# Attention kernel: PV done for two groups of keys at a time, with 16 tiles of probabilities instead of 8

## The chip, the cores and the metric

The kernel runs on one core of one Trainium2 chip. The metric is the device time of one execution in microseconds (us); the median of three runs stands for the kernel. Engines are named as in the profile: PE is TensorE's matmuls, PEld its weight loads, PEldq its sequencer, DVE VectorE, ACT ScalarE, POOL GpSimd, SP SyncE.

## The reference

A transformer layer on 4 sequences of 2048 tokens with 256 features: attention with 16 heads of 16 features and a linear position bias, then a feed-forward part with FP4-quantised operands, each followed by residual and layer norm. The change touches the attention alone:

```python
q = split_heads(inputs @ Wq + bq)
k = split_heads(inputs @ Wk + bk)
v = split_heads(inputs @ Wv + bv)
scores = jnp.einsum('bhqd,bhkd->bhqk', q, k) * scale + bias[None]
attn = jax.nn.softmax(scores, axis=-1)
ctx = jnp.einsum('bhqk,bhkd->bhqd', attn, v)
```

## The kernel before, in words

Three blocks run one after the other: projections, attention, feed-forward. The attention block makes 64 steps. A step is one batch entry, four heads (`HG`) and 512 queries (`QC`), against all 2048 keys in 16 groups (`KT`) of 128 keys. A tick is one head of one group, so a step has 64 ticks. The loop over steps is unrolled by two (`j` is 0 or 1), with a branch back (L436) after each second step.

For each tick PE does one score matmul (L629) into one of three PSUM banks, the ring (`ring`); ACT takes the exponential of the bank into a tile of `probs` (L703). The biggest score of each query must be known before its exponentials, so the same PE stream also computes scores a second time, one step ahead, for the row maxima. A max slot is two matmuls (L544) into one of two PSUM tensors of 1024 columns (`max_bank`), which DVE reduces in one instruction (L714). There are two slots in a group, behind its first and third tick. PV (L560, `pv_group`) multiplies a group's four probability tiles with the values; the four heads use four strips of 32 columns of the array and add up in `pv_bank` over the 16 groups.

All order on an engine is the order in which the program is written; engines meet through semaphores. These waits matter here:

- A score matmul waits until the exponential three places back in the ring has read its bank (`ring_free`). Twice in a step other work takes a place in the ring: the context's transposes (L623) ahead of tick 10 and the transposes of the maxima (L553) ahead of tick 55.
- Slot n of the maxima waits until slot n-2 is reduced: `pe.wait_ge(mslot, slots_done + (SLOTS + slot - 1))`, then `max_slot`. The reduction of a slot waits for its second matmul.
- PV of group g-1 stands behind the four scores of group g, and waits for the exponentials of group g-1. PV of a step's last group stands behind group 0 of the next step; then ACT copies the sum out (`copy_ctx`, L683) between ticks 3 and 4.
- The exponentials of group g wait for PV of group g-2, since `probs` has two groups of tiles.

In the loop most waits stand against a register's value, so PE's sequencer executes them itself, ahead of the matmul that it then issues.

Of the kernel before, what the change touches and what calls it, by code (L numbers as in the profile page):

```python
# [22 lines left out]
P = 128  # L23
HG = 4
NG = H // HG
UNITS = B * NG
QC = 512
STEPS = UNITS * (S // QC)
KT = S // P
# [14 lines left out]
TICKS = HG * KT  # L44
# [3 lines left out]
MAXT_TICK = HG * 13 + 3  # L48
MAX_GROUPS = 13
EARLY = PER_GROUP * (KT - MAX_GROUPS)  # L50


def ring_order():
# [13 lines left out]
RING_AT = {what: n for n, what in enumerate(RING)}  # L67
# [301 lines left out]
def attend_block(nc, io, keep, scratch):  # L369
# [3 lines left out]
    with ExitStack() as ctx:  # L373
        sb = lambda n, s, d=f32: ctx.enter_context(nc.sbuf_tensor(n, s, d))
# [2 lines left out]
        qst = sb("q_stack", [K_ALL, 2 * ROW], bf16)  # L377
        kst = sb("k_stack", [K_ALL, 2 * ROW], bf16)
        vb = [sb(f"v_step{j}", [P, KT, HG, 32]) for j in range(2)]
        probs = sb("probs", [P, 2 * HG, QC])  # L380
        ctxT = sb("ctxT", [P, QC])
        ctxn = sb("ctxn", [P, QT, HG * D])
        rden = sb("rden", [P, QT, HG])
# [5 lines left out]
        ring = [ps(f"ring{i}", [P, QC]) for i in range(3)]  # L389
# [52 lines left out]
        with nc.Block() as block:  # L442
# [95 lines left out]
            def _(pe):  # L538
# [18 lines left out]
                def pv_group(exps, step, j, g):  # L557
                    pe.wait_ge(exped, exps + HG * (g + 1))
                    for h in range(HG):
                        mm = nc.tensor.matmul(pvbank[32 * h:32 * h + 32, :], vb[j][:, g, h, :],  # L560
                                              probs[:, (HG * g + h) % (2 * HG), :], start=g == 0, stop=g == KT - 1)
                    mm.then_inc(pv, 1)

                def ring_free(n, step, exps, first):
# [28 lines left out]
                def step_body(it, j, first, last):  # L593
                    def value(i, number, most):


                        if j == 0 or isinstance(it, int):
                            held_values[i] = held(pe, regs[i], number(), most)
                        return held_values[i]

                    step = value(0, lambda: 2 * it, STEPS) + j
                    exps = value(1, lambda: 2 * TICKS * it, TICKS * STEPS) + TICKS * j
                    keys = value(2, lambda: keys_at(it), ROW)
                    queries = value(3, lambda: queries_at(it), ROW + 2 * QC) + QC * j

                    pe.get_value_cache().nocache = True
                    pe.wait_ge(m_rows, 16 * (step + 1))
                    no_second = isinstance(it, int) and it == LAST
                    for g in range(KT):
                        if g == MAX_GROUPS and not no_second and not (isinstance(it, int) and unit(it + 1) == 0):  # L610
                            pe.wait_ge(loaded, loads)
                        for h in range(HG):
                            t = HG * g + h
                            if t == MAXT_TICK and not last:
                                n = RING_AT["maxt", 0]
                                ring_free(n, step, exps, first)
                                max_transposes(step + 1, n % 3)
                            if t == CTX_TICK and not first:
                                n = RING_AT["ctx", 0]
                                ring_free(n, step, exps, first)  # L620
                                pe.wait_ge(ctx_copied, step)
                                for i in range(QT):
                                    mm = nc.tensor.transpose(ring[n % 3][:, i * P:(i + 1) * P],  # L623
                                                             ctxT[:, i * P:(i + 1) * P], keep["ident"][:])
                                mm.then_inc(ctx_tr, 1)
                            n = RING_AT["score", t]
                            if not (last and RING[n - 3][0] == "maxt"):
                                ring_free(n, step, exps, first)
                            nc.tensor.matmul(ring[n % 3][:], kst[0:K_ALL, bass.ds(keys + (h * S + g * P), P)],  # L629
                                             qst[0:K_ALL, bass.ds(queries + h * S, QC)],  # L630
                                             start=True, stop=True).then_inc(score, 1)
                            if t == 0:
                                slots_done = value(4, lambda: 2 * SLOTS * it, SLOTS * STEPS) + SLOTS * j
                                if j == 0:

                                    keys1, queries1 = keys, queries + QC
                                else:
                                    keys1, queries1 = held_values[5], held_values[6]
                            elif t == 1:
                                pe.wait_ge(ones_ready, step + 1)  # L640
                            elif t == 3:
                                pe.wait_ge(v_ready, step + 1)
                            elif t == HG * 4 + 1:

                                keys2 = value(5, lambda: keys_at(it + 1), ROW)
                            elif t == HG * 4 + 3:
                                queries2 = value(6, lambda: queries_at(it + 1), ROW + 2 * QC) + QC * j
                            elif t == HG * 5 + 1:
                                loads = value(7, lambda: UNIT_LOADS * unit(it + 1), UNIT_LOADS * UNITS * 2)
                            if h % 2 == 0:  # L650
                                slot = EARLY + PER_GROUP * g + h // 2
                                if slot < SLOTS and not last:
                                    pe.wait_ge(mslot, slots_done + (SLOTS + slot - 1))
                                    max_slot(queries1, keys1, slot)
                                elif slot >= SLOTS and not no_second:
                                    pe.wait_ge(mslot, slots_done + (SLOTS + slot - 1))
                                    max_slot(queries2, keys2, slot - SLOTS)
                        if g:
                            if g == 1 and not first:
                                pe.wait_ge(ctx_copied, step)  # L660
                            pv_group(exps, step, j, g - 1)
                        elif not first:
                            pv_group(exps - TICKS, step, 1 - j, KT - 1)
                    pe.get_value_cache().nocache = False

                over_steps(pe, step_body)
                pv_group(TICKS * (STEPS - 1), STEPS - 1, 1, KT - 1)
                n = RING_AT["ctx", 0]
                pe.wait_ge(exped, TICKS * STEPS)
                pe.wait_ge(ctx_copied, STEPS)  # L670
# [4 lines left out]
            @block.scalar  # L675
            def _(act):
                def evacuate_max(step):
                    act.wait_ge(m_tr, step + 1)
                    nc.scalar.copy(mrows[:], ring[RING_AT["maxt", 0] % 3][:].bitcast(bf16)[0:2 * HG, 0:QC]).then_inc(m_evac, 1)  # L679

                def copy_ctx(step):
                    act.wait_ge(pv, KT * (step + 1))
                    nc.scalar.copy(ctxT[:], pvbank[:]).then_inc(ctx_copied, 1)  # L683

                evacuate_max(0)

                regs = registers(act, "act_base", 3)

                def step_body(it, j, first, last):
                    step = held(act, regs[0], 2 * it + j, STEPS)  # L690
                    scores = held(act, regs[1], TICKS * (2 * it + j), TICKS * STEPS)
                    groups = held(act, regs[2], KT * (2 * it + j), KT * STEPS)
                    act.get_value_cache().nocache = True
                    for t in range(TICKS):
                        g = t // HG
                        if t % HG == 0 and not (first and g < 2):
                            act.wait_ge(pv, groups + (g - 1))
                        if t == HG and not first:
                            copy_ctx(step - 1)
                        if t == MAXT_TICK and not last:  # L700
                            evacuate_max(step + 1)
                        act.wait_ge(score, scores + (t + 1))
                        nc.scalar.activation(probs[:, t % (2 * HG), :], ring[RING_AT["score", t] % 3][:],  # L703
                                             ACT.Exp).then_inc(exped, 1)
                    act.get_value_cache().nocache = False

                over_steps(act, step_body)
                copy_ctx(STEPS - 1)

# [503 lines left out]
```

## Time and profile before

| | |
|---|---|
| runs | 3905.83 us median of three (3905.31 to 3905.91) |
| span of the profiled execution | 3905.1 us |
| PE busy | 3808.7 us (98%) |
| PE weight loads | 1463.7 us (37%) |
| DVE busy | 3244.6 us (83%) |
| ACT busy | 2649.0 us (68%) |
| score matmuls of the attention | from 252.6 to 3207.3 us |

The span is the profiled execution from its first to its last instruction. Busy time counts each moment in which at least one instruction of the engine was recorded; a matmul's record is longer than the distance to the next one, since they overlap in the array. The attention takes about three quarters of the span, and its pattern repeats with each group of keys.

### The profile page before, as it was taken

The numbers are of one execution on the slowest core, as the hardware profiler recorded it, in microseconds if no ns is written. First come the engines' busy times: TensorE is split into PE (matmuls) and PEld (weight loads), VectorE is DVE, ScalarE is ACT, GpSimd is POOL, SyncE is SP. The second block draws the span as 40 slices with busy tenths as digits, with TensorE's granted clock in tenths as the row PEclk, the third lists the DMA queues.
The fourth block names the chain that finished last, engine by engine and source line by source line (L and its number), as shares of the span: only waits on it lengthen the run. The fifth ranks groups of instructions, "written<-read, shape, count | busy, mean of one in ns | idle before, by whom it ended". The sixth has DMA issues, their size and how long they took to land. (4 is left out here: it accounts for less than half of the span.)

```text
span 3905.1 us, 77352 instructions
## 1 busy us (share of the span) xinstructions
PE 3808.7 (98%) x20140; PEld 1463.7 (37%) x20140; DVE 3244.6 (83%) x3936; ACT 2649.0 (68%) x4945; POOL 564.7 (14%) x843
## 2 busy tenths in 40 slices
PE   9889999999999999999999999999999989999998
PEld 5513333333333333333333333333333326666665
DVE  7778888888888888888888888888888838999997
ACT  5537777777777777777777777777777773333333
POOL 0000000000000000000000000000000006777776
PEclk9969999999999999999999999999999999999999
DMA  7730202020202011120202020202020001111110
GB/s 204 186 56 4 37 3 37 3 36 3 36 3 36 9 30 25 15 36 3 36 3 36 3 36 4 36 3 36 3 36 3 3 20 34 40 36 40 36 40 21
DMA packets 103373, 123.90 MB, mean 32 GB/s; under 512 B 42604, under 2 KB 95492, under 8 KB 100252
## 3 DMA queue, kind: packets, MB, share of 16 engines
q1 hardware_dynamic: 103334, 123.41, 15.8%
q8 instruction: 21, 0.34, 0.0%
q14 instruction: 18, 0.15, 0.0%
HBM read 80.91 MB, written 41.94 MB: 31 GB/s over the span
## 5 line engine op out<-in xcount | busy, mean ns | idle before, releaser
L714 DVE TENSOR_REDUCE slot_max<-max_bank 128x1 f32<-128x1024 f32 x2048 | 2416.7, 1219 | 488.9 <-PE max_bank L544 488.8
L703 ACT ACTIVATE probs<-ring 128x512 f32<-128x512 f32 x4096 | 2235.6, 598 | 646.1 <-PE ring L629 590.2
L629 PE MATMUL ring<-q_stack,k_stack 104*128 (+1 forms) x4096 | 1408.5, 382 | 6.5 <-ACT probs L703 6.1
L544 PE MATMUL max_bank<-k_stack,q_stack 102*128 (+1 forms) x4096 | 1238.6, 383 | 26.4 <-DMA k_stack<-k_parts 21.0
L560 PE MATMUL pv_bank<-probs,v_step 128*32 128x512 f32 x8192 | 1091.0, 605 | 0.1
L629 PEld LDWEIGHTS ring<-q_stack,k_stack 104*128 (+1 forms) x4096 | 392.6, 96 | 1248.0 <-issue 843.5
L544 PEld LDWEIGHTS max_bank<-k_stack,q_stack 102*128 (+1 forms) x4096 | 398.2, 98 | 416.2 <-DVE slot_max L714 37.1
L525 POOL TENSOR_TENSOR v_step<-ones 128x64 f32<-128x64 f32 x64 | 19.3, 302 | 2855.0 <-PE pv_bank L560 2854.9
L935 PE MATMUL gu_bank<-gate_up_T,xqT 128*128 128x352 f32 x1024 | 332.4, 468 | 23.1 <-ACT xqT L1027 23.0
L560 PEld LDWEIGHTS pv_bank<-probs,v_step 128*32 128x32 f32 x8192 | 161.1, 108 | 401.6 <-ACT probs L703 365.8
L935 PEld LDWEIGHTS gu_bank<-gate_up_T,xqT 128*128 128x128 f32 x1024 | 186.3, 191 | 129.9 <-ACT xqT L1027 46.9
L1008 PE MATMUL d_bank<-down_T,hqT 128*128 128x256 f32 (+1 forms) x768 | 190.8, 390 | 1.4 <-ACT hqT L1037 0.8
L1058 ACT ACTIVATE out_tile<-z,nbias,rstd 128x256 f32<-128x256 f32 x64 | 38.4, 600 | 208.8 <-POOL nbias L919 208.8
L1008 PEld LDWEIGHTS d_bank<-down_T,hqT 128*128 128x128 f32 (+1 forms) x768 | 141.7, 191 | 50.3 <-issue 21.3
L1037 ACT COPY hqT<-h_bank 128x384 f32<-128x384 f32 x64 | 30.6, 478 | 180.1 <-PE h_bank L985 180.1
L885 POOL TENSOR_TENSOR h_small<-h,rs_tie 128x704 f32<-128x704 f32 x64 | 99.9, 1561 | 6.1 <-POOL rs_tie L895 2.1
L885 POOL TENSOR_TENSOR hq<-h_small,h_scale 128x704 f32<-128x704 f32 x64 | 88.7, 1386 | 3.9 <-DVE h_small L133 3.9
L679 ACT COPY max_rows<-ring 8x512 bf16<-8x512 bf16 x64 | 36.5, 570 | 60.7 <-PE ring L553 60.7
L128 DVE SCALAR_TENSOR_TENSOR h_big<-h_c,h_small 128x704 f32<-128x704 f32 x64 | 75.7, 1182 | 0.1
L882 POOL TENSOR_TENSOR rstd<-var_eps,minus_half 128x1 f32<-128x1 f32 x128 | 72.2, 564 | 10.0
L969 PE MATMUL o_bank<-wo,cT 128*128 128x256 f32 x256 | 69.4, 396 | 0.5 <-DVE y L1135 0.5
L880 POOL TENSOR_TENSOR var_eps<-mean_var,eps 128x1 f32<-128x1 f32 x128 | 64.0, 500 | 19.5 <-DVE mean_var L1126 11.6
(102 smaller groups left out, 2073.0 us busy)
## 6 DMA issues: line engine op xcount, KB each, us to landing
k_stack<-k_parts SPq DMA_DIRECT2D x96, 256.0 KB
q_parts<-parts_q SPq DMA_DIRECT2D x64, 192.0 KB, 2.9
k_parts<-parts_k SPq DMA_DIRECT2D x64, 192.0 KB, 3.1
q_stack<-q_parts SPq DMA_DIRECT2D x15, 768.0 KB
xT<-in_xT SPq DMA_DIRECT2D x16, 512.0 KB, 3.7
context<-ctxn SPq DMA_DIRECT2D x64, 128.0 KB, 2.0
ctx_in<-context SPq DMA_DIRECT2D x64, 128.0 KB, 2.0
x_in<-in_x SPq DMA_DIRECT2D x64, 128.0 KB, 2.1
```

Of the source, the lines that this page charges most:

```text
L128: self.nc.vector.scalar_tensor_tensor(self.big, self.c, 1.5, self.small, mybir.AluOpType.max, mybir.AluOpType.add).then_inc(self.done[6], 1)
L544: mm = nc.tensor.matmul(mbank[n % 2][:, i * 512:(i + 1) * 512], qst[0:K_MAX, bass.ds(b + (h * S + qt * P), P)], kst[0:K_MAX, bass.ds(kb + ...
L560: mm = nc.tensor.matmul(pvbank[32 * h:32 * h + 32, :], vb[j][:, g, h, :], probs[:, (HG * g + h) % (2 * HG), :], start=g == 0, stop=g == KT ...
L629: nc.tensor.matmul(ring[n % 3][:], kst[0:K_ALL, bass.ds(keys + (h * S + g * P), P)], qst[0:K_ALL, bass.ds(queries + h * S, QC)], start=Tru ...
L703: nc.scalar.activation(probs[:, t % (2 * HG), :], ring[RING_AT["score", t] % 3][:], ACT.Exp).then_inc(exped, 1)
L714: nc.vector.tensor_reduce(smax[:, n:n + 1], mbank[n % 2][:], axis=AX.X, op=ALU.max).then_inc(mslot, 1)
L880: nc.gpsimd.tensor_tensor(ve[i][:], mv[i][:, 1:2], eps[:], ALU.add).then_inc(s[f"ve{i + 1}"], 1)
L882: nc.gpsimd.tensor_tensor(rstd[i][:], ve[i][:], mhalf[:], ALU.pow).then_inc(s[f"rstd{i + 1}"], 1)
L885: return nc.gpsimd.tensor_tensor(out[:].rearrange("p (b w) -> p b w", w=16), q[:].rearrange("p (b w) -> p b w", w=16), sc[:].unsqueeze(2). ...
L935: mm = nc.tensor.matmul(G[:, 2 * which + half, 0:F // 2], xqT[:, k * P:(k + 1) * P], keep["gu"][:, k, which, half * 352:half * 352 + 352], ...
L969: mm = nc.tensor.matmul(OB[:, 0:E], cT[:, k * P:(k + 1) * P], wo[:, k, :], start=k == 0, stop=k == 1)
L1008: mm = nc.tensor.matmul(DB[:, 0:E], hqT[0:w, k * P:(k + 1) * P], keep["down"][0:w, k, :], start=k == 0, stop=k == HT - 1)
```

## The change

`PV_GROUPS` is 2. After the scores of each even group g, PE now does PV of groups g-2 and g-1, one right behind the other, and none after odd groups. At group 0 these are groups 14 and 15 of the step before. `probs` holds four groups of tiles (`HELD * HG` is 16 tiles), and the exponentials wait for PV once in two groups.

```diff
+PV_GROUPS = 2
+HELD = 2 * PV_GROUPS
...
-        probs = sb("probs", [P, 2 * HG, QC])
+        probs = sb("probs", [P, HELD * HG, QC])
...
-                                              probs[:, (HG * g + h) % (2 * HG), :], start=g == 0, stop=g == KT - 1)
+                                              probs[:, (HG * g + h) % (HELD * HG), :], start=g == 0, stop=g == KT - 1)
...
-                        if g:
-                            if g == 1 and not first:
-                                pe.wait_ge(ctx_copied, step)
-                            pv_group(exps, step, j, g - 1)
-                        elif not first:
-                            pv_group(exps - TICKS, step, 1 - j, KT - 1)
+                        if g % PV_GROUPS == 0:
+                            for back in range(PV_GROUPS, 0, -1):
+                                if g:
+                                    if g == back and not first:
+                                        pe.wait_ge(ctx_copied, step)
+                                    pv_group(exps, step, j, g - back)
+                                elif not first:
+                                    pv_group(exps - TICKS, step, 1 - j, KT - back)
...
-                pv_group(TICKS * (STEPS - 1), STEPS - 1, 1, KT - 1)
+                for back in range(PV_GROUPS, 0, -1):
+                    pv_group(TICKS * (STEPS - 1), STEPS - 1, 1, KT - back)
...
-                        if t % HG == 0 and not (first and g < 2):
-                            act.wait_ge(pv, groups + (g - 1))
+                        if t % (PV_GROUPS * HG) == 0 and not (first and g < HELD):
+                            act.wait_ge(pv, groups + (g - PV_GROUPS))
...
-                        nc.scalar.activation(probs[:, t % (2 * HG), :], ring[RING_AT["score", t] % 3][:],
+                        nc.scalar.activation(probs[:, t % (HELD * HG), :], ring[RING_AT["score", t] % 3][:],
```

The lines behind the new constants stand two further down in the changed kernel: its scores are L631, its max slots L546, its PV L562, its branch back L438.

On PE, in the middle of a step, the kernel before has one PV (its first matmul and the three others) between the fourth score of a group and the first of the next:

```order
L629 MATMUL ring<-q_stack,k_stack 128x512 [waits exp_done]
L560 MATMUL pv_bank<-probs,v_step 32x512 [waits exp_done]
L560 MATMUL pv_bank<-probs,v_step 32x512 x3
L629 MATMUL ring<-q_stack,k_stack 128x512 [waits exp_done]
L544 MATMUL max_bank<-k_stack,q_stack 128x512 [waits slot_max_done]
L544 MATMUL max_bank<-k_stack,q_stack 128x512
L629 MATMUL ring<-q_stack,k_stack 128x512 [waits exp_done] x2
L544 MATMUL max_bank<-k_stack,q_stack 128x512 [waits slot_max_done]
L544 MATMUL max_bank<-k_stack,q_stack 128x512
L629 MATMUL ring<-q_stack,k_stack 128x512 [waits exp_done]
```

The changed kernel has at the same place two PVs, and behind them the scores and max slots of two groups without one:

```order
L562 MATMUL pv_bank<-probs,v_step 32x512 [waits exp_done]
L562 MATMUL pv_bank<-probs,v_step 32x512 x3
L562 MATMUL pv_bank<-probs,v_step 32x512 [waits exp_done]
L562 MATMUL pv_bank<-probs,v_step 32x512 x3
L631 MATMUL ring<-q_stack,k_stack 128x512 [waits exp_done]
L546 MATMUL max_bank<-k_stack,q_stack 128x512 [waits slot_max_done]
L546 MATMUL max_bank<-k_stack,q_stack 128x512
L631 MATMUL ring<-q_stack,k_stack 128x512 [waits exp_done] x2
L546 MATMUL max_bank<-k_stack,q_stack 128x512 [waits slot_max_done]
L546 MATMUL max_bank<-k_stack,q_stack 128x512
L631 MATMUL ring<-q_stack,k_stack 128x512 [waits exp_done] x2
L546 MATMUL max_bank<-k_stack,q_stack 128x512 [waits slot_max_done]
```

Four max slots now stand between one PV and the next, where there were two. The second place is the branch back to the next two steps. Before, PE has a PV ahead of it:

```order
L629 MATMUL ring<-q_stack,k_stack 128x512
L558 REGISTER_ALU
L560 MATMUL pv_bank<-probs,v_step 32x512 [waits exp_done]
L560 MATMUL pv_bank<-probs,v_step 32x512 x3
L436 REGISTER_ALU
L436 COMPARE_AND_BRANCH
```

After the change, the branch follows on the last score of group 15 directly:

```order
L574 REGISTER_ALU
L631 ISA [waits exp_done]
L631 MATMUL ring<-q_stack,k_stack 128x512
L438 REGISTER_ALU
L438 COMPARE_AND_BRANCH
```

The PV of that place moved behind the scores of group 0 of the next step.

## Rows read from the trace of the kernel before

**Rows 1.** The page, parts 1 and 2: PE's busy time, and its clock in 40 slices.

```profile
PE 3808.7 (98%) x20140; PEld 1463.7 (37%) x20140; DVE 3244.6 (83%) x3936; ACT 2649.0 (68%) x4945; POOL 564.7 (14%) x843
...
PEclk9969999999999999999999999999999999999999
```

**Rows 2.** Timeline, one group: start us, us, engine line op names xcount [idle before <-releaser].

```profile
1501.98 1.07 PE L560 MATMUL pv_bank<-probs,v_step 128*32 128x512 f32 x8
1502.97 0.10 PEld L629 LDWEIGHTS ring<-q_stack,k_stack 104*128 x1 [0.84 <-issue]
1502.97 0.39 PE L629 MATMUL ring<-q_stack,k_stack 104*128 x1
...
1503.20 0.60 PE L544 MATMUL max_bank<-k_stack,q_stack 102*128 x2
1503.40 2.23 ACT L703 ACTIVATE probs<-ring 128x512 f32<-128x512 f32 x4 [0.61 <-PE ring L629]
1503.42 0.31 PEld L629 LDWEIGHTS ring<-q_stack,k_stack 104*128 x2
1503.64 0.60 PE L629 MATMUL ring<-q_stack,k_stack 104*128 x2
1503.84 2.35 DVE L714 TENSOR_REDUCE slot_max<-max_bank 128x1 f32<-128x1024 f32 x2 [0.48 <-PE max_bank L544]
...
1504.07 0.59 PE L544 MATMUL max_bank<-k_stack,q_stack 102*128 x2
...
1504.50 0.38 PE L629 MATMUL ring<-q_stack,k_stack 104*128 x1
...
1504.81 0.64 PE L560 MATMUL pv_bank<-probs,v_step 128*32 128x512 f32 x4
```

**Rows 3.** Groups of 1500 to 1700 us: busy us, mean ns | idle before.

```profile
L714 DVE TENSOR_REDUCE slot_max<-max_bank 128x1 f32<-128x1024 f32 x139 | 164.1, 1219 | 31.5 <-PE max_bank L544 31.5
L703 ACT ACTIVATE probs<-ring 128x512 f32<-128x512 f32 x276 | 150.8, 599 | 42.9 <-PE ring L629 38.9
```

**Rows 4.** Timeline, the opening, where PE does max slots alone.

```profile
209.41 4.71 DVE L714 TENSOR_REDUCE slot_max<-max_bank 128x1 f32<-128x1024 f32 x4
...
210.69 2.17 PE L544 MATMUL max_bank<-k_stack,q_stack 102*128 102x512 bf16 x4 [0.18 <-DVE slot_max L714]
```

**Rows 5.** Timeline, group 1 of a step: exponentials, and a score's weight load behind them.

```profile
2015.71 1.58 ACT L703 ACTIVATE probs<-ring 128x512 f32<-128x512 f32 x3
...
2016.47 0.10 PEld L629 LDWEIGHTS ring<-q_stack,k_stack 104*128 x1 [0.27 <-issue]
```

**Rows 6.** Timeline of PE at a branch back: last score before it, first after it.

```profile
2010.79 0.38 PE L629 MATMUL ring<-q_stack,k_stack 104*128 x1
...
2012.10 0.39 PE L629 MATMUL ring<-q_stack,k_stack 104*128 x1
```

**Rows 7.** The same place by line: PE's sequencer, ns min/median/max, first and last start.

```profile
L436 PEldq ALU_OP  x1: 32/32/32, 2010.6 to 2010.6; - x1
...
L429 PEldq FUSED_REGOPS  x3: 88/110/143, 2011.3 to 2012.0; - x3
```

**Rows 8.** Timeline of PE around the context's transposes.

```profile
1509.53 0.60 PE L623 MATMUL ring<-ident,ctxT 128*128 128x128 f32 x4
1509.96 0.38 PE L629 MATMUL ring<-q_stack,k_stack 104*128 x1
```

**Rows 9.** Timeline around the transposes of the maxima.

```profile
2004.27 0.60 PE L544 MATMUL max_bank<-k_stack,q_stack 102*128 x2
...
2005.11 0.10 PEld L629 LDWEIGHTS ring<-q_stack,k_stack 104*128 x1
```

**Rows 10.** ACT's copy of the maxima, once in a step, from 1500 to 1700 us.

```profile
L679 ACT COPY max_rows<-ring x4: 570/570/570, 1542.3 to 1681.2; 8x512 bf16<-8x512 bf16 x4
```

**Rows 11.** Timeline, the last step, which has no max slots.

```profile
3165.68 0.82 PE L629 MATMUL ring<-q_stack,k_stack 104*128 104x512 bf16 x3
...
3168.14 0.82 PE L629 MATMUL ring<-q_stack,k_stack 104*128 104x512 bf16 x3
```

## The prediction

> **What bounds the kernel now.** I read the page first: PE is busy 98% of the span, and at full clock in nearly every slice [rows 1]. Busy time proves little here, because a matmul's record (0.38 us) is longer than its distance to the next one, so I took distances between starts from the timeline of one group [rows 2]. PV starts at 1501.98 and again at 1504.81: a group is 2.83 us, two are 5.67 (half a rounding unit added). In it PE goes from the first score (1502.97) to the fourth (1504.50) in 1.53 us, seven distances of 0.218. From the fourth score to PV it is 0.31, and from PV to the next score 0.99. A distance of 0.218 holds between scores and max matmuls alike, so nothing inside the group waits: PE's array sets the pace. DVE and ACT sit idle until PE has something for them, 0.48 and 0.61 us in each group [rows 2, 3]. DVE is the closer of the two: two reductions take 2.35 of 2.83 us.
>
> PV loses time at both of its ends. Its first half is one batch of four matmuls that end 0.64 after the first start, the second half ends at 1.07, and a matmul takes 0.61 and 0.59 in them, so the halves start about 0.455 apart. Going in costs 0.31 where 0.218 is the pace, coming out 0.54 (0.99 less 0.455) where 0.455 is. That is 0.09 each time, and it is what joining two PVs can save.
>
> **The change part by part.** I follow one pair of groups on PE, from its first score s0 at time 0: s0, m0 (two matmuls), s1, s2, m1, s3, s4, m2, s5, s6, m3, s7, then two PVs.
>
> Array alone. Fifteen distances of 0.218 are 3.27. PV follows after 0.31. The PVs have four halves, so three distances of 0.455 and one of 0.54, 1.905 together. The pair is 5.49 against 5.67: a gain of 0.18. The price of the one thing that the trace does not show, a PV started right behind another with nothing to wait for, lies between a half's distance (0.455) and the cost of a normal way out and in (0.54 + 0.09 = 0.63). I take 0.455, since the next weights are of the same shape and go into the same strips as those between the halves.
>
> The maxima. This is where it goes wrong. m0 starts at 0.23, DVE starts its reduction r0 at 0.87 (1503.84 less 1502.97, both before and after the change). Two reductions take 2.35 with 1.22 for one, so r1 starts 1.14 later: 2.01. The reductions end at 2.08 and 3.22. From the end of a record to the matmul that waited for it I take 0.17: where the wait is in the sequencer, an exponential that began at 2015.71 and took 0.60 let a weight load start at 2016.47, 0.16 later [rows 3, 5]; where it is not, the opening shows PE idle for 0.18 in its turn with DVE [rows 4]. m2 needs r0 and m3 needs r1. On pace alone m2 would start at 9 distances (1.96) and m3 at 13 (2.83). With the waits m2 starts at 2.25, and m3 at 3.39, not at 3.12. Before, one of PV's 1.0 us stood between m1 and m2, and the wait was met long before. Behind m3 stand its second matmul and s7 (two distances, 3.83), then PV at 4.14, and the pair ends at 6.04. So a pair loses 0.55 in waits, gives 0.18 of it back, and is 0.37 us longer. DVE is idle through both PVs: r2 and r3 end at about 5.5, and the two banks can hold no more work for it.
>
> Five of a step's eight pairs are of this plain kind: 5 x 0.37 = 1.85 us a step. The others:
> - Groups 1 and 2. The context's transposes add 0.43 before [rows 8]. Now they lie in the stretch that waits, but the ring is also shorter by one place, so that score 8 waits for exponential 5 and score 11 for exponential 9; in the same bookkeeping, with exponentials 0.60 long, 0.49 apart (1.58 for three) [rows 5], m3 starts at 3.62 and the pair ends at 6.28. Before it was 6.10: +0.18.
> - Groups 13 and 14. The transposes of the maxima cost 0.41 before: 2004.27 to 2005.11 is 0.84, less two distances [rows 9]. Now they are partly swallowed. Score 58 waits for exponential 55, which stands behind ACT's copy of 0.57 [rows 10]. The pair ends at 6.17 against 6.08: +0.09.
> - Group 15 and the next step's group 0. At a branch back (every second step) PE's sequencer starts the branch at 2010.6 and the next score's load is at 2012.10, 1.5 us, all of it beside a PV before [rows 6, 7]. That cover is gone, as the second place of the change's order shows. The sequencer can begin at 1.2, when s3 is issued after its wait for exponential 0, so s4 starts at 2.7 instead of 1.84, and the slower issue behind it leaves the pair at 6.54. Without a branch it is 6.04. The mean of 6.29 is 0.54 above before, where a boundary already cost about 0.08.
>
> The sum is 2.66 us a step. Check on before: eight pairs of 5.67, 0.43, 0.41 and 0.08 are 46.28; the trace has (1681.2 - 1542.3) / 3 = 46.3 [rows 10]. With 62 such steps it is 165 us.
>
> The first step, with three groups ahead of its first PV, and the last, which has no max slots, I take at 3 us each. In the last a group takes 2.46 [rows 11], set by the ring's wait for exponentials; two groups without a PV between them wait for the fourth to seventh, which I estimate at 5.3 against 4.92 a pair, eight times. Projections and feed-forward don't change. The doubled buffer costs nothing by itself: the exponentials' wait for PV was met before (ACT waits for scores [rows 2]), and a pair of PVs reads tiles three groups before they are written again. SP's and POOL's work keeps its place; both wait on counts reached once a step or less.
>
> The sum is 3905.1 (the span, 0.7 below the median) + 171 + 0.7 = 4077 us.
>
> **The rivals.**
> - The second PV doesn't follow closely (0.63 instead of 0.455, the other bound). Each pair is 0.18 longer, about 510 pairs, 92 us: 4169 at the far end, and 4123 if only half of it is lost. For it: nothing in the trace has two PVs in free flow. Against it: score weights load while an earlier matmul runs (1503.42, during the max matmuls) [rows 2], so the array takes new weights beside work. The Trainium skill, "TensorE: Matmul & The Clock Gate", Part 3, "What overlaps and what doesn't", says that weight loads overlap with matmuls in flight only when their row group differs. All PV tiles use all rows, so by it the second PV would pay its way in, as at the half-way rival; the row of 1503.42, an overlap with the same rows, speaks against it. Chance 0.14.
> - Faster. The waits for the maxima don't bind, and a pair takes the array's 5.49: 512 x 0.18 = 93 us less, 3813. It needs m3 at 2.83 on a reduction r1 that is done by 2.66. With r0 begun at 0.87 that leaves 1.79 for two reductions that take 2.35. It turns from slower to faster when the waits cost under 0.18 of the 0.55. The only thing for it is that PE's matmul ends are modelled, so that DVE's data could in truth be there earlier; but its start is measured. Chance 0.06.
> - Half of the stall. PE and DVE shift against each other, for instance when a late m3 leaves r3 running so that m0 of the next pair starts ahead of it, and the pair loses 0.2 rather than 0.37: 4077 less 0.17 x 310, about 4000 with the branches hidden as well. Against it: DVE is idle when each pair begins, so nothing carries over. Chance 0.10.
> - The ring or the sequencer adds more than I have, on pairs where I count on the DVE alone: above 4170. Chance 0.04.
>
> **How the numbers follow.** My forecast, 4035 to 4120 by an error of 0.1 us a pair either way, has 0.66. The range 3985 to 4165 leaves out the fast case and the ends of the others. A change under 0.2% (8 us) is about what a measurement of this kernel can't tell from none; it would need waits and saving to cancel. Of the half stall's 0.10 I give 0.03 to that and 0.01 to faster, so faster is 0.07, same 0.03, and slower 0.90 (0.66, 0.14, 0.04 and the remaining 0.06).
>
> **What would show it.** Timeline of one pair in the middle of a step: two PVs whose first starts are 0.91 apart; a score 1.0 behind the second; then DVE's four reductions, m2 about 0.3 and m3 about 0.3 late, with the wait put down to DVE; a pair of 6.04. DVE idle about 1.4 us in each pair in one piece. In the list of waits, PE's max slots on DVE should rise to well over 100 us. At a branch back, 1.2 to 1.3 us between the last score and the first. Wrong would be: m3 at full pace behind s6 (then the fast rival), or PVs 1.1 apart (the first rival).

## The result and the profile after

The changed kernel takes 4055.98 us (median of 4 runs, 4055.07 to 4056.69), the kernel before 3905.87 on the same chip: 1.0385 times as long, 95% interval 1.0372 to 1.0397. The profiled execution has a span of 4054.9 us, 149.8 more than before. I had said 4077, between 3985 and 4165.

The page after, parts 1 and 5, in the groups that answer to [rows 1, 3]:

```profile
PE 3894.5 (96%) x20140; PEld 1543.1 (38%) x20140; DVE 3211.0 (79%) x3936; ACT 2610.2 (64%) x4945; POOL 564.6 (14%) x843
...
L719 DVE TENSOR_REDUCE slot_max<-max_bank 128x1 f32<-128x1024 f32 x2048 | 2377.9, 1217 | 672.1 <-PE max_bank L546 672.0
```

The work is the same to the instruction. PE is busy for 86 us more, though it does nothing more, and DVE idles 183 us more than the 488.9 us that it had before. Busy time shows little more than half of the loss (86 of 150). The lines on the scores show that all of it is in the attention: the first and the last score lie 3106.3 us apart (252.4 to 3358.7), and lay 2954.7 apart before (252.6 to 3207.3), 151.6 more.

```profile
L631 PE MATMUL ring<-q_stack,k_stack x4096: 376/381/634, 252.4 to 3358.7; 104*128 x182, 104*128 104x512 bf16 x14
```

One plain pair of groups after the change, from the timeline, answers to [rows 2]:

```profile
1499.97 0.16 PEld L562 LDWEIGHTS pv_bank<-probs,v_step 128*32 128x32 f32 x8 [0.23 <-issue]
1499.98 1.92 PE L562 MATMUL pv_bank<-probs,v_step 128*32 128x512 f32 x16
1500.43 0.13 PEld L562 LDWEIGHTS pv_bank<-probs,v_step 128*32 128x32 f32 x4 [0.30 <-issue]
1500.86 0.13 PEld L562 LDWEIGHTS pv_bank<-probs,v_step 128*32 128x32 f32 x4 [0.30 <-issue]
...
1501.83 0.39 PE L631 MATMUL ring<-q_stack,k_stack 104*128 x1
...
1502.06 0.60 PE L546 MATMUL max_bank<-k_stack,q_stack 102*128 x2
...
1502.69 4.62 DVE L719 TENSOR_REDUCE slot_max<-max_bank 128x1 f32<-128x1024 f32 x4 [1.38 <-PE max_bank L546]
...
1503.36 0.70 PE L631 MATMUL ring<-q_stack,k_stack 104*128 x2
...
1504.09 0.60 PE L546 MATMUL max_bank<-k_stack,q_stack 102*128 x2
...
1504.53 0.60 PE L631 MATMUL ring<-q_stack,k_stack 104*128 x2
...
1505.22 0.60 PE L546 MATMUL max_bank<-k_stack,q_stack 102*128 x2
...
1505.97 1.92 PE L562 MATMUL pv_bank<-probs,v_step 128*32 128x512 f32 x16
```

The names are the prediction's: s0 to s7 are the pair's scores, m0 to m3 its max slots. With s0 at 0 (1501.83), the third slot m2 starts at 2.26 and the fourth, m3, at 3.39, within a hundredth of where the prediction had them (2.25 and 3.39). DVE starts at 0.86, works through four reductions without a gap and then stands still for 1.38 us. The pair is 5.99 us (1499.98 to 1505.97), against 5.67 before.

The joined PVs take 1.85 us from their start to the next score (1499.98 to 1501.83), not 1.905. The weight loads show the halves: 0.45 for the first, 0.43 for the next (1500.43, 1500.86). So joining saves 0.23 us in a pair, not 0.18: 0.14 where PE leaves PV (once instead of twice) and 0.09 where it enters. The waits cost 0.55, a net loss of 0.32.

The list of waits labels them in a way that I hadn't foreseen (engine line waited for: us in total, times, longest us). First three lines after the change, then the one on the max slots before it:

```profile
PEld ring L631 <- issue: 728.5, 1427, 1.2
...
PEld max_bank L546 <- issue: 256.3, 807, 0.4
...
PEld max_bank L546 <- DVE slot_max L719: 29.6, 51, 1.4
```

```profile
PEld max_bank L544 <- issue: 1.6, 6, 0.3
```

PE's sequencer executes these waits itself, and the profile calls the time in which the engine then stands "issue". Who looks only for the name of DVE finds 30 us; the stall stands in the line above it, 256.3 us where there were 1.6 before.

### The profile page after: what moved, and what is told of

It is laid out like the page before. It is cut to its first block and busy times, and to the rows that moved or that the text cites. A ratio compares the mean times of both kernels' runs of the same rounds, so it can differ in the third digit from the quotient of the medians.

```text
span 4054.9 us, 76810 instructions
## 1 busy us (share of the span) xinstructions
PE 3894.5 (96%) x20140; PEld 1543.1 (38%) x20140; DVE 3211.0 (79%) x3936; ACT 2610.2 (64%) x4945; POOL 564.6 (14%) x843
## 5 line engine op out<-in xcount | busy, mean ns | idle before, releaser
L719 DVE TENSOR_REDUCE slot_max<-max_bank 128x1 f32<-128x1024 f32 x2048 | 2377.9, 1217 | 672.1 <-PE max_bank L546 672.0
L708 ACT ACTIVATE probs<-ring 128x512 f32<-128x512 f32 x4096 | 2197.0, 599 | 782.8 <-PE ring L631 733.6
L631 PE MATMUL ring<-q_stack,k_stack 104*128 (+1 forms) x4096 | 1398.6, 383 | 29.9 <-ACT probs L708 23.4
L546 PE MATMUL max_bank<-k_stack,q_stack 102*128 (+1 forms) x4096 | 1244.9, 386 | 61.4 <-DMA k_stack<-k_parts 21.5
L562 PE MATMUL pv_bank<-probs,v_step 128*32 128x512 f32 x8192 | 985.2, 598 | 5.9 <-ACT probs L708 5.6
L631 PEld LDWEIGHTS ring<-q_stack,k_stack 104*128 (+1 forms) x4096 | 392.2, 96 | 1104.0 <-issue 731.9
L546 PEld LDWEIGHTS max_bank<-k_stack,q_stack 102*128 (+1 forms) x4096 | 391.8, 97 | 590.2 <-issue 256.9
L562 PEld LDWEIGHTS pv_bank<-probs,v_step 128*32 128x32 f32 x8192 | 214.1, 109 | 447.5 <-issue 356.9
L688 ACT COPY ctxT<-pv_bank 128x512 f32<-128x512 f32 x64 | 37.6, 587 | 81.9 <-PE pv_bank L562 81.9
```

The source lines that it names most:

```text
L546: mm = nc.tensor.matmul(mbank[n % 2][:, i * 512:(i + 1) * 512], qst[0:K_MAX, bass.ds(b + (h * S + qt * P), P)], kst[0:K_MAX, bass.ds(kb + ...
L708: nc.scalar.activation(probs[:, t % (HELD * HG), :], ring[RING_AT["score", t] % 3][:], ACT.Exp).then_inc(exped, 1)
L719: nc.vector.tensor_reduce(smax[:, n:n + 1], mbank[n % 2][:], axis=AX.X, op=ALU.max).then_inc(mslot, 1)
```

## The experiments

Each was compared with the kernel before on the same chip. "Plain pair" is the distance between the starts of two joined PVs from group 4 to 12 in the timeline.

**1. Is it DVE's reductions?** Only the last 512 columns of a slot are reduced; the maxima are then those of half of the keys.

```diff
-nc.vector.tensor_reduce(smax[:, n:n + 1], mbank[n % 2][:], axis=AX.X, op=ALU.max).then_inc(mslot, 1)
+nc.vector.tensor_reduce(smax[:, n:n + 1], mbank[n % 2][:, 512:1024], axis=AX.X, op=ALU.max).then_inc(mslot, 1)
```

> The changed kernel with DVE reducing only the last 512 of each max slot's 1024 columns (the row maxima then come from half of the keys). My theory, that the pair waits for DVE's reductions with two banks: the waits of m2 and m3 vanish, but the ring's waits for exponentials (score s4 by 0.1 us, s6 by 0.1 us) come out from under them, so a plain pair goes from 5.99 to about 5.65 us and the kernel to about 3935 us. Rival one, that DVE alone holds it and the ring never waits: the array's 5.44 us a pair and about 3860 us. Rival two, that PE's sequencer or the joined PVs themselves hold it: no change from 4056 us.

Measured: 3937.85 us, ratio 1.0079 (1.0062 to 1.0096). A plain pair takes 5.67 to 5.71 us. Its timeline on PE, and the reductions:

```profile
1515.30 1.92 PE L562 MATMUL pv_bank<-probs,v_step 128*32 128x512 f32 x16
1517.16 0.39 PE L631 MATMUL ring<-q_stack,k_stack 104*128 x1
...
1518.69 0.70 PE L631 MATMUL ring<-q_stack,k_stack 104*128 x2
1519.25 0.60 PE L546 MATMUL max_bank<-k_stack,q_stack 102*128 x2
1519.69 0.68 PE L631 MATMUL ring<-q_stack,k_stack 104*128 x2
...
1520.98 0.64 PE L562 MATMUL pv_bank<-probs,v_step 128*32 128x512 f32 x4
```

```profile
L719 DVE TENSOR_REDUCE slot_max<-max_bank x2048: 680/692/694, 206.6 to 3189.7; 128x1 f32<-128x512 f32 x187
```

m2 starts at 2.09 instead of 2.26, and m3 is right behind the scores. The two pairs of scores are recorded 0.70 and 0.68 long, where two at full pace are 0.60: those are the ring's waits, 0.1 and 0.08, that lay under the others. In the list of waits the max slots' time under "issue" falls from 256.3 to 56.2 us. So the cause is shown, and both rivals are out: with the maxima's waits gone the pair is just where single PVs had it, not at the array's 5.44. The kernel is 118 us faster, and that holds something that I hadn't counted: the next run shows it.

**2. The same on the kernel before.** The edit is the same, made to the kernel before.

> The kernel before with the same halved reductions. PE's array sets its pace and DVE has slack in each group: 3906 us, unchanged within 0.2%. If DVE also held the kernel before, it would fall.

Measured: 3888.93 us, ratio 0.9959 (0.9945 to 0.9973), not unchanged. The plain pairs of groups are 5.67 as before. The gain is in the opening, where PE does 32 slots in turn with DVE: the first score starts at 236.8 us instead of 252.6.

```profile
L629 PE MATMUL ring<-q_stack,k_stack x4096: 376/379/634, 236.8 to 3190.2; 104*128 x182, 104*128 104x512 bf16 x14
```

Run 1 has the same gain in it, a little smaller:

```profile
L631 PE MATMUL ring<-q_stack,k_stack x4096: 376/381/634, 239.2 to 3240.9; 104*128 x182, 104*128 104x512 bf16 x14
```

Its first score starts 13 us earlier than the changed kernel's (239.2 against 252.4), and from the first score to the last it takes 3001.7 us instead of 3106.3. So the steps gave 105 us, 70% of the loss of 150. Against run 2, run 1 is still 49 us slower; runs 4 and 5 account for 33 and 9 us of that kind, at the step's edge and in the sequencer, and the rest was not taken apart by a run.

**3. The larger buffer alone.** PV after each group, 16 tiles.

```diff
-PV_GROUPS = 2
-HELD = 2 * PV_GROUPS
+PV_GROUPS = 1
+HELD = 4
```

> The changed kernel with PV after every group again (PV_GROUPS is 1), but with 16 tiles of probabilities. The buffer alone does nothing: 3906 us, within 0.2% of before. If the larger buffer itself cost time (another place in memory), it would stand above 3914 us.

Measured: 3906.03 us, ratio 1.0001 (0.9991 to 1.001). The buffer does nothing.

**4. The pair at the step's edge undone.**

```diff
-                        if g % PV_GROUPS == 0:
+                        if g == KT - 1:
+                            pv_group(exps, step, j, g - 1)
+                        elif g == 0:
+                            if not first:
+                                pv_group(exps - TICKS, step, 1 - j, KT - 1)
+                        elif g % PV_GROUPS == 0:
...
```

> The changed kernel with one of the eight pairs of a step undone: PV of group 14 stands behind group 15's scores again, and PV of group 15 behind group 0's of the next step. The boundary pair goes from 6.53 (with the branch back) and 5.99 us (without) to about 5.75 and 5.67, so the kernel loses 31 x 0.78 + 32 x 0.32 = 34 us: 4022 us. If the branch's cover by a PV were worth nothing, only 0.32 a step would go: 4036 us.

Measured: 4022.69 us, ratio 1.03 (1.0283 to 1.0317), 33 us below the changed kernel, as expected with the branch's cover counted (4022, and 4036 without). The branch needs its cover. In the changed kernel the last score before a branch starts at 1515.48 and the first behind it at 1516.54, 1.06 us later; the profile puts this down to ACT, which had long been done:

```profile
1515.48 0.38 PE L631 MATMUL ring<-q_stack,k_stack 104*128 x1
1516.54 0.39 PE L631 MATMUL ring<-q_stack,k_stack 104*128 x1 [0.68 <-ACT probs L708]
```

**5. A stall that I hadn't predicted.** In even steps the pair of groups 3 and 4 takes 6.30 to 6.34 us where its neighbour takes 5.99 (starts of the joined PVs in the changed kernel):

```profile
1524.84 1.92 PE L562 MATMUL pv_bank<-probs,v_step 128*32 128x512 f32 x16
1531.18 1.93 PE L562 MATMUL pv_bank<-probs,v_step 128*32 128x512 f32 x16 [0.20 <-ACT probs L708]
1537.17 1.92 PE L562 MATMUL pv_bank<-probs,v_step 128*32 128x512 f32 x16
```

PE's sequencer computes two register values there. The edit computes them behind a PV:

```diff
-                            elif t == HG * 4 + 1:
-                                keys2 = value(5, lambda: keys_at(it + 1), ROW)
-                            elif t == HG * 4 + 3:
-                                queries2 = value(6, lambda: queries_at(it + 1), ROW + 2 * QC) + QC * j
-                            elif t == HG * 5 + 1:
-                                loads = value(7, lambda: UNIT_LOADS * unit(it + 1), UNIT_LOADS * UNITS * 2)
...
+                        if g == 4:
+                            keys2 = value(5, lambda: keys_at(it + 1), ROW)
+                        elif g == 6:
+                            queries2 = value(6, lambda: queries_at(it + 1), ROW + 2 * QC) + QC * j
+                        elif g == 8:
+                            loads = value(7, lambda: UNIT_LOADS * unit(it + 1), UNIT_LOADS * UNITS * 2)
```

> The changed kernel with the three register values of the next steps (computed by PE's sequencer in groups 4 and 5 of each even step) moved right behind a pair of PVs, where the array has 1.8 us of work. In the changed kernel the pair of groups 3 and 4 takes 6.31 us in even steps against 5.99 in odd ones. If the sequencer's bare work is the cause, this goes to 5.99: 31 x 0.32 = 10 us less, 4046 us. If it is something else of that pair (a load, the next unit's keys), nothing changes: 4056 us.

Measured: 4047.41 us, ratio 1.0362 (1.0348 to 1.0376), and the pair takes 6.00:

```profile
1519.14 1.92 PE L562 MATMUL pv_bank<-probs,v_step 128*32 128x512 f32 x16
1525.14 1.92 PE L562 MATMUL pv_bank<-probs,v_step 128*32 128x512 f32 x16
```

**6. Buffers or throughput?** Each slot is cut in two: 512 columns, one matmul, one reduction, and four half-sized places in the same two PSUM tensors. A half slot waits for the one four back.

```diff
-SLOTS = HG * (QC // P) * 2
+SLOTS = HG * (QC // P) * 4
...
-                    for i in range(2):
-                        mm = nc.tensor.matmul(mbank[n % 2][:, i * 512:(i + 1) * 512],
+                    mm = nc.tensor.matmul(mbank[n // 2 % 2][:, n % 2 * 512:(n % 2 + 1) * 512],
...
-                            if h % 2 == 0:
-                                slot = EARLY + PER_GROUP * g + h // 2
+                            for slot in (EARLY + PER_GROUP * g + h, EARLY + PER_GROUP * g + h + 1) if h % 2 == 0 else ():
...
-                                    pe.wait_ge(mslot, slots_done + (SLOTS + slot - 1))
+                                    pe.wait_ge(mslot, slots_done + (SLOTS + slot - 3))
```

> The changed kernel with the max slots cut in two: 512 columns each in four half-sized buffers of the same PSUM, all matmuls in the same order, one reduction (0.69 us with 512 columns in the halved experiment) for each. DVE's total work even rises. If the wait is for a buffer to come free (my theory), a matmul waits for a half as long a reduction and a plain pair falls to about 5.68, as with the halved reductions, and the kernel to about 3955 us (the opening isn't shortened here). If DVE's throughput is what holds the pair, it stays at 5.99 or rises: 4056 us or more.

Measured: 4091.95 us, ratio 1.0473 (1.0457 to 1.0489): slower, against my number. But the plain pairs did what I said. They are 5.74 to 5.77 us (1508.90 to 1514.67), while DVE had more to do than before:

```profile
1508.90 1.92 PE L561 MATMUL pv_bank<-probs,v_step 128*32 128x512 f32 x16
...
1514.67 0.64 PE L561 MATMUL pv_bank<-probs,v_step 128*32 128x512 f32 x4
```

So what held the pair is how much has to be reduced before a buffer comes free, not DVE's throughput. What cost the time is told under run 9.

**7. Half slots one at a time.** As run 6, with one half slot behind every score.

```diff
-                            for slot in (EARLY + PER_GROUP * g + h, EARLY + PER_GROUP * g + h + 1) if h % 2 == 0 else ():
+                            for slot in (EARLY + PER_GROUP * g + h,):
```

> As the fine slots, but one half slot behind each score instead of two behind every second. The scores then come 0.44 us apart, so that the ring's waits for exponentials go as well: a plain pair 5.5 us, and the kernel about 3890 us with the boundary pairs as they are, less than before. Rival: PE's sequencer needs about 0.25 us for each matmul with its own register wait, 4.0 us for sixteen against the array's 3.5; then a pair stays near 5.8 and the kernel near 3980 us.

Measured: 4153.73 us, ratio 1.0632 (1.0616 to 1.0648). Plain pairs take 5.58 to 5.63 us, between my 5.5 and the rival's 5.8. Towards the end of a pair matmuls start 0.25 apart instead of 0.218:

```profile
1519.38 1.92 PE L561 MATMUL pv_bank<-probs,v_step 128*32 128x512 f32 x16
...
1523.44 0.39 PE L630 MATMUL ring<-q_stack,k_stack 104*128 x1
1523.69 0.39 PE L545 MATMUL max_bank<-k_stack,q_stack 102*128 x1
1523.93 0.39 PE L630 MATMUL ring<-q_stack,k_stack 104*128 x1
...
1524.99 0.64 PE L561 MATMUL pv_bank<-probs,v_step 128*32 128x512 f32 x4
```

```profile
1521.67 4.03 ACT L706 ACTIVATE probs<-ring 128x512 f32<-128x512 f32 x8 [1.82 <-PE ring L630]
```

This run alone can't say that it is the sequencer. ACT's eight exponentials start 0.49 apart, so that the fourth ends at 1523.74, and the score that needs its bank loads its weights 0.19 later (1523.93). The ring would let one score through every 0.49 us, which is the same pace. Run 11 parts the two.

**8. The same slots with single PVs.** The edits of runs 6 and 7, made to the kernel before.

> The kernel before with the same fine, alternating slots and PV after every group: the array sets the pace with the same number of matmuls, so no change from 3906 us within 0.3%. If it is faster by itself, the gain of the run with pairs isn't the pairs'.

Measured: 4185.81 us, ratio 1.072 (1.0703 to 1.0736). I had said no change. The loss doesn't hang on the joined PVs.

**9. DVE's loop body.** In runs 6 to 8 DVE stood still at places where nothing was awaited. Run 7's waits of DVE (total, times, longest), one pass of the loop in its timeline with the branch back of DVE's sequencer (ns min/median/max, first and last start), and the queue of instruction transfers (packets, MB) beside that of the changed kernel:

```profile
DVE slot_max L717 <- issue: 244.9, 43, 9.6
```

```profile
1459.93 6.07 DVE L717 TENSOR_REDUCE slot_max<-max_bank 128x1 f32<-128x512 f32 x10 [8.01 <-issue]
...
1470.80 0.69 DVE L717 TENSOR_REDUCE slot_max<-max_bank 128x1 f32<-128x512 f32 x1 [4.81 <-issue]
```

```profile
L438 DVEq COMPARE_BRANCH  x3: 63/63/63, 1451.2 to 1652.8; - x3
...
L438 DVEq FUSED_REGOPS  x3: 229/229/229, 1459.6 to 1662.4; - x3
```

```profile
q14 instruction: 165, 1.35, 0.1%
```

```profile
q14 instruction: 19, 0.15, 0.0%
```

The edit is run 7's kernel with DVE's loop over single steps, so that its body is as long as in the kernel before:

```diff
-                over_steps(dve, step_body)
+                for n in range(2):
+                    one_step(n, n == 0, False)
+                with dve.Fori(2, 2 * LAST) as n:
+                    one_step(n, False, False)
+                for n in range(2 * LAST, STEPS):
+                    one_step(n, False, n == STEPS - 1)
```

> The fine alternating slots with joined PVs, and DVE's loop over single steps instead of two at a time, so that its body is again as long as in the kernel before (64 reductions). In the three fine runs DVE stood still for 2.5 to 9.6 us once or more in each pass of its loop, waiting for nothing, and the trace had 165 transfers of instructions where the kernel before has 18. If the longer loop body is the cause, those go and each step takes what the undisturbed ones took (47.3 us with a branch back, about 46.6 without): 3945 us. If it isn't, it stays at 4154 us.

Measured: 3953.93 us, ratio 1.0125 (1.011 to 1.0141): 200 us less than run 7. The transfers of instructions are back to 19, and DVE's waits under "issue" are gone from the list. The Trainium skill, "Runtime: NRT & Kernel Launch", section "Instruction fetch mechanics", says that a taken branch whose target is outside the stretch of instructions that the engine holds forces a fetch before execution goes on. Run 7's trace agrees at the branch: DVE's sequencer takes it at 1451.2, and the loop's next register instruction follows at 1459.6. The gap ahead of 1470.80 stands in the middle of the body, where DVE takes no branch.

The gaps differ from pass to pass, and not all of the 200 us is DVE's own standing still. Three stretches of run 7 (us, busy time and instructions of PE, PEld, DVE, ACT and POOL, then PE's granted clock, the DMA engines' share, GB/s):

```profile
1455.00:1460.00 5.00, 1.09 (x9) 0.10 (x1) 0.07 (x1) 1.08 (x2) 1.27 (x2) 1.00 1.04 185
1460.00:1465.00 5.00, 4.22 (x12) 1.60 (x13) 5.00 (x9) 2.49 (x5) 0.00 (x0) 0.66 0.98 144
1557.00:1562.00 5.00, 4.10 (x26) 1.18 (x24) 1.85 (x4) 3.09 (x6) 0.00 (x0) 1.00 0.02 5
```

Where the kernel's own transfers (queries and keys, from 1450.8) keep the DMA engines full, the pass has two gaps, 8.01 and 4.81 us. In the next pass they are idle at the branch (share 0.02), and it has one, 3.15 us. All 30 passes alternate in this way, 8.0 to 9.6 and 4.1 to 6.2 us in one and 3.15 to 3.4 us in the next. That the busy DMA engines lengthen the gaps is not shown by a run of its own. And after PE had stood still for 4.69 us, its granted clock was 0.66 from 1460 to 1465, with matmuls 0.43 apart instead of 0.218 (the lower of its two levels, 1.2 GHz, for part of the stretch).

**10. All mends together:** run 9 with the edits of runs 4 and 5.

> As the last, with the boundary pair undone and the register values behind a pair of PVs, the two mends of the runs before. Each took what the trace said: about 10 us and some 35 us less. 3945 - 45 = 3900 us, just under the kernel before; between 3885 and 3915. If single PVs with fine slots do as well, the pairs aren't what brings it.

Measured: 3902.92 us, ratio 0.9994 (0.9985 to 1.0003). Level with before.

**11. Run 9 with single PVs.** The edits of runs 6, 7 and 9, made to the kernel before.

> Fine alternating slots and the single-step loop of DVE with PV after every group. Undisturbed pairs of groups took 5.69 us in the run without the loop's mend against 5.67 in the kernel before; the pair with the context's transposes 6.46 against 6.11. So slower than before by about 0.02 x 5 x 62 + 0.35 x 62 + some at the boundaries: 3945 us, and slower than joined PVs with all mends.

Measured: 3971.04 us, ratio 1.0168 (1.0153 to 1.0184). I had said 3945. It has neither the pairs nor their unmended edge, and is 17 us above run 9. Plain pairs of groups are 5.69 us here and 5.57 to 5.63 there, so joining PVs does pay once its waits are gone. In both, groups 1 and 2, with the context's transposes, take longer than before (6.30 to 6.32 and 6.25 to 6.28 against 6.11), though not the 6.46 that I had put down for run 11; I didn't follow that up. What I hadn't counted is group 3: it takes 3.20 to 3.25 us where a plain group takes 2.84, about 24 us in 62 steps. Its matmuls on PE:

```profile
1540.93 0.39 PE L628 MATMUL ring<-q_stack,k_stack 104*128 x1
1541.17 0.39 PE L543 MATMUL max_bank<-k_stack,q_stack 102*128 x1
1541.42 0.39 PE L628 MATMUL ring<-q_stack,k_stack 104*128 x1
```

All eight are 0.24 to 0.25 apart from the first on, and here the exponentials that the scores wait for are long done (the fourth score starts at 1542.41, its exponential ended at 1541.95). So a pace of 0.25 is shown where nothing is waited for: it is the sequencer's.

**12. Joined PVs only where they pay.** Run 10, with groups 15, 0, 1 and 2 as in the kernel before.

```diff
+                        elif g in (1, 2):
+                            if g == 1 and not first:
+                                pe.wait_ge(ctx_copied, step)
+                            pv_group(exps, step, j, g - 1)
...
-                            for slot in (EARLY + PER_GROUP * g + h,):
+                            slot = EARLY + PER_GROUP * g + h
+                            if 3 <= g <= 14:
+                                slots_now = (slot,)
+                            else:
+                                slots_now = (slot, slot + 1) if h % 2 == 0 else ()
+                            for slot in slots_now:
...
-                                    pe.wait_ge(mslot, slots_done + (SLOTS + slot - 3))
+                                    if slot == slots_now[0]:
+                                        pe.wait_ge(mslot, slots_done + (SLOTS + slots_now[-1] - 3))
```

> The kernel of the last step but one (fine alternating slots, joined PVs, all mends), with joined PVs only from group 3 to 14: groups 15, 0, 1 and 2 have single PVs and their half slots two at a time behind every second score with one wait for both, as in the kernel before. There the runs have 5.93 us for the mean boundary and 6.26 for groups 1 and 2, the kernel before 5.77 (with its branch) and 6.11. If each part keeps the time that it has by itself, this takes 0.16 + 0.15 us off each of 62 steps, 19 us: 3884 us, 0.5% under the kernel before. If the sequencer, busier with half slots, sets these stretches too, it stays at 3903 us.

Measured: 3883.24 us, ratio 0.9941 (0.9927 to 0.9954), 0.6% faster than the kernel before. Besides the shown edit, DVE's normalisation of the context moves by one half slot. Both kinds in its timeline, joined pairs of 5.57 to 5.63 us and single groups of 2.83 to 2.97:

```profile
1509.95 1.92 PE L561 MATMUL pv_bank<-probs,v_step 128*32 128x512 f32 x16
1515.53 1.92 PE L561 MATMUL pv_bank<-probs,v_step 128*32 128x512 f32 x16
...
1536.51 1.06 PE L561 MATMUL pv_bank<-probs,v_step 128*32 128x512 f32 x8
1539.45 1.07 PE L561 MATMUL pv_bank<-probs,v_step 128*32 128x512 f32 x8
```

No run has these mends with single PVs throughout, so the share of joining in the 22 us isn't isolated; the pairs (5.6 against 5.67 before) say where it would lie.

## Why the prediction held, and where its terms were off

The direction, the cause and the size came out: 4056 against 4077, inside the likeliest case's own range. Part of that closeness is luck: the array's term made my number too high, and a stall that I missed made it too low. My inner band, 4035 to 4120, was drawn a little tight for what it was said to be: 0.1 us in each of a step's eight pairs is 50 us, not 42. By its steps:

- **The array's part.** Right in kind, 0.05 us too small in size: the pair's PVs take 1.85 us, since the later halves are 0.43 apart and not 0.455. The array alone would need 5.44. In 62 steps of five plain pairs this is 15 us of the 21 by which I was too high.
- **The rival on the second PV's way in** (and with it the rule of the Trainium skill, "TensorE: Matmul & The Clock Gate", Part 3, "What overlaps and what doesn't", on weight loads, taken strictly) is out: the second PV's weight loads begin during the first PV's matmuls (1500.43), and it follows after half a PV's time.
- **The waits of m2 and m3.** Right to a hundredth, by the timeline, and shown by run 1 to be the cause. Run 6 adds which resource it is: halves of the same two PSUM tensors shorten the wait with no less work for DVE.
- **Missed: the ring in the plain pair.** The fast rival had a pair at the array's 5.49 once the maxima don't bind. Run 1 takes them away, and the pair is 5.67 to 5.71, held by the scores' waits for exponentials, which lay under the others. So of the 0.55 only about 0.3 could come back that way, and the rival's 3813 us had a wrong price: without the maxima's waits the plain pairs would have gained nothing.
- **Groups 1 and 2** take 6.20 us (said 6.28), **groups 13 and 14** 6.13 (6.17), **the boundary** 6.52 to 6.56 with a branch (6.54) and 5.99 without (6.04). The trace of run 1 has the first two at the same 6.20 and 6.13, so that these pairs hang on the ring and not on DVE at all. I had worked groups 1 and 2 out by the ring too, and that held. With a branch the total is right by luck: the score behind it starts 2.59 after the pair's first (1513.95 to 1516.54), not 2.7, 1.06 behind the last one and not 1.2 to 1.3; and from there to PV it is 2.10, where my sum leaves 1.94.
- **Missed: groups 3 and 4 in even steps,** 6.30 to 6.34 instead of 6.04. I had priced the lost cover at the branch, where the order showed it, but not for the sequencer's work inside the step. It costs 9 to 10 us (run 5), and it hid part of the term above.
- **First and last step.** Said 3 us each. The last took 2.8 us more (42.0 against 39.2, first to last score); the first took 0.2 less.
- **What would show it.** Besides the 1.2 to 1.3 at the branch, one sign was wrong: I wanted PE's wait on DVE well over 100 us in the list of waits, and it stands there at 29.6, with the stall under "issue".

In the experiments my numbers failed three times. In run 2 I had overlooked the opening, which is DVE's; in runs 6 to 8 I had counted DVE's work but not the length of its code; and in run 11 not the sequencer's pace in group 3.

## What to carry to other kernels

Moving work of one engine together takes it away from between the other work, and that may have been what let a second engine keep up: before joining two bursts, count the stretch that is left without them against the buffers, not against the partner's busy share (DVE idled 1.38 of 5.99 us and still set the pace), and look for the branches and register arithmetic that the burst had covered. Where merging pays on the array but loses in waits, halve the granule that is handed over, and watch the loop body's length as you do.

## What the runs showed of the hardware

- Going from full-width matmuls to PV in 32-column strips and back cost PE about 0.09 us each way (0.31 instead of 0.218 going in, 0.54 instead of 0.455 coming out); a second PV right behind follows at 0.43 us for each half, where the first half of a burst takes 0.455.
- Reductions of 1024 columns from PSUM start 1.14 us apart and those of 512 columns are 0.69 us long; eight of the latter took 4.88 us in one piece (runs 6 and 7), 0.60 from one to the next, against 4.62 us for four of the former.
- PE's sequencer issued matmuls that each have their own wait against a register 0.25 us apart, slower than the array's 0.218 (run 11, group 3). Behind a joined PV the first matmuls of run 7 are 0.22 apart and the last 0.25, which I read as the sequencer getting ahead during the burst.
- With 64 reductions in DVE's loop body the trace shows no wait of DVE under "issue" (run 9). With 128 the kernel moved 165 packets of instructions instead of 19, and DVE stood still for up to 9.6 us at a time, 245 us in all; the kernel took 200 us more (run 7 against run 9).
- After PE stood still for 4.69 us its granted clock was 0.66 over the next 5 us, with matmuls 0.43 apart instead of 0.218 (run 7).
